# DMA transposes for three of four windows of the attention output, and later output projections, in a transformer layer on eight cores

### What does this kernel compute?

```python
x = layernorm(x + local_attention(x, W_qkv, rotary) @ W_out)        # x: (16, 2048, 1024)
wg, wu, wd = w_gate / 127, w_up / 127, w_down / 127                 # int32, hidden 3072
x = layernorm(x + (silu(x @ wg.T) * (x @ wu.T)) @ wd.T)
```

### Which lines change?

In tiles 1 to 7, the attention output of windows 0 to 2 is transposed by DMA (`turn_attn`, two halves of 512 features on SyncE's queue) instead of TensorE and ScalarE. The output projection of window w moves from the end of step 2w + 2 to the end of step 2w + 3, and its residual and norm on VectorE move with it. In the last tile the projection of window 2 comes ahead of that step's down projection. A half of `attn_tm` is written again only when its DMA transpose has landed, and a DMA transpose into `attn_fm` waits for the projection that read it. The banks of the projection, and the waits on them, are set anew. The last tile's six extra loads each get a wait on the count of finished PV groups. (Context cut; lines with only "..." mark what is left out.)

```diff
 V_BANKS_0 = [4, 5, 6, 7, 0, 1, 2, 3]
 D_BANK = [6, 7, 6, 7, 6, 7, 6, 7]
-O_BANK = [[7, 6], [7, 6], [7, 6], [6, 7]]
+def o_bank(t, w, half):
+    if w < 3 and t == 0 or w == 2 and t == NT - 1:
+        return 7 - half
+    return 6 + half
 def bank_of(t, i):
...
                     if p >= 2:
                         e.wait_ge(G["r2"], 8 * (t - 1) + p - 1)
                     return
-                if p == 2:
-                    e.wait_ge(G["r2"], 8 * (t - 1) + 1)
-                elif p >= 3:
-                    e.wait_ge(G["r1"], 8 * t + p - 2)
+                if p == 2 or p == 3:
+                    e.wait_ge(G["r2"], 8 * (t - 1) + p - 1)
+                elif p >= 4:
+                    e.wait_ge(G["r1"], 8 * t + p - 3 + (1 if p == 7 and t == NT - 1 else 0))
             def transp(t, w):
                 e.wait_ge(G["nrm"], 8 * t + 2 * w + 2 if t else 7 + w // 2)
...
                 mm.then_inc(G["t_mm"], 1)
             def outp(t, w):
-                e.wait_ge(G["t_ev"], 4 * t + w + 1)
-                if t == 0 and w == 0:
-                    e.wait_ge(G["wo"], 16 * 8)
+                if t == 0:
+                    e.wait_ge(G["t_ev"], w + 1)
+                    if w == 0:
+                        e.wait_ge(G["wo"], 16 * 8)
+                elif w == 3:
+                    e.wait_ge(G["t_ev"], t_count(t))
+                else:
+                    e.wait_ge(G["at_turn0"], 16 * (3 * (t - 1) + w + 1))
+                    e.wait_ge(G["at_turn1"], 16 * (3 * (t - 1) + w + 1))
                 for half in range(2):
                     if t == 0:
...
                             e.wait_ge(G["qk_ev"], 20 - half)
                         else:
                             e.wait_ge(G["r1"], 2 * w - 1 + half if w < 3 else 6 - half)
-                    elif w == 3 and half == 0:
-                        e.wait_ge(G["r1"], 8 * t + 6)
-                    elif t:
-                        e.wait_ge(G["r2"], 8 * (t - 1) + (2 * w + 2 + half if w < 3 else 8))
+                    elif w == 3 and t == NT - 1:
+                        e.wait_ge(G["r2"] if half else G["r1"], 8 * t if half else 8 * t + 6)
+                    elif w == 3:
+                        e.wait_ge(G["r1"], 8 * t + 5 + half)
+                    else:
+                        e.wait_ge(G["r2"], 8 * (t - 1) + 2 * w + 3 + half - (1 if w == 2 and t == NT - 1 else 0))
                     for f in range(DC):
-                        mm = e.matmul(out=bank(O_BANK[w][half]), lhsT=attn_fm[:, f * 128:(f + 1) * 128],
+                        mm = e.matmul(out=bank(o_bank(t, w, half)), lhsT=attn_fm[:, f * 128:(f + 1) * 128],
                                       rhs=wo[:, f * 1024 + half * 512:f * 1024 + (half + 1) * 512],
                                       start=(f == 0), stop=(f == DC - 1))
                     mm.then_inc(G["o_mm"], 1)
...
                 e.wait_ge(G["rope"], 8 * (t + 1))
                 for p in range(NPAIR):
                     if p:
-                        if p >= 3 and p % 2 == 1:
-                            e.wait_ge(G["t_ev"], 4 * t + (p - 3) // 2 + 1)
                         pv(t, p - 1)
                     scores(t, 2 * p)
                     if p == 0:
...
                         down(prev, 0, HC // 2, HC)
                         continue
                     scores(t, 2 * p + 1)
-                    if p % 2 == 0:
-                        w = (p - 2) // 2
+                    if p == 7 and t == NT - 1:
+                        outp(t, 2)
                         d_bank_free(t, p)
-                        down(prev, p, 0, HC // 2)
-                        transp(t, w)
-                        down(prev, p, HC // 2, HC)
-                        outp(t, w)
-                    else:
-                        d_bank_free(t, p)
-                        if p == 7 and t == NT - 1:
-                            down(prev, p, 0, 14)
-                            continue
-                        down(prev, p, 0, HC)
+                        down(prev, p, 0, 14)
+                        continue
+                    d_bank_free(t, p)
+                    down(prev, p, 0, HC)
+                    if p >= 3 and p % 2 == 1:
+                        outp(t, (p - 3) // 2)
                 pv(t, 7)
                 if t == NT - 1:
...
                                  bias=consts[:, 0:1], scale=consts[:, 5:6]).then_inc(G["exp"], 1)
             def t_out(t, w):
-                e.wait_ge(G["t_mm"], 4 * t + w + 1)
+                e.wait_ge(G["t_mm"], w + 1 if t == 0 else t_count(t))
                 e.copy(out=attn_fm[:], in_=tr16 if t else tr16_0[w % 2]).then_inc(G["t_ev"], 1)
             def ty_out(t, w):
...
                     exp(t, 2 * p)
                     exp(t, 2 * p + 1)
                     if p % 2 == 0 and p >= 2:
-                        if t:
-                            rstd_2(t - 1, (p - 2) // 2)
-                        t_out(t, (p - 2) // 2)
-                    elif p >= 3:
-                        rstd_1(t, (p - 3) // 2)
+                        rstd_2(t - 1, (p - 2) // 2)
+                    if p % 2 == 0 and p >= 4:
+                        rstd_1(t, (p - 4) // 2)
                 if nxt:
                     rstd_2(t - 1, 3)
                     qkv_out(t + 1, ORDER[0])
-                t_out(t, 3)
+                    t_out(t, 3)
+                    rstd_1(t, 2)
+                else:
+                    rstd_1(t, 2)
+                    t_out(t, 3)
                 if nxt:
                     qkv_out(t + 1, ORDER[1])
                     qkv_out(t + 1, ORDER[2])
...
                 e.reciprocal(out=recb.ap().unsqueeze(2), in_=pv3[:, :, 64:65]).then_inc(G["rec"], 1)
                 e.wait_ge(G["rec"], n + 1)
                 half = p % 2
+                if t and p >= 2:
+                    e.wait_ge(G[f"at_turn{half}"], 16 * (3 * (t - 1) + p // 2))
                 if t == 0:
                     g = p // 2
                     e.tensor_tensor(out=attn0_w[:, 2 * half:2 * half + 2, 256 * g:256 * g + 256].rearrange(
...
                     e.wait_ge(xt_ld[n % 2], 16 * max(1, n // 2))
                 xw = xt0[n - 2] if n in (2, 3) else xt[n % 2]
                 hs = slice(half * 512, (half + 1) * 512)
-                if t == 0 and w and half == 0:
+                if n and half == 0:
                     e.wait_ge(G["y"], n)
                 e.wait_ge(G["o_mm"], 2 * n + half + 1)
-                e.tensor_tensor(out=r1[:, hs], in0=bank(O_BANK[w][half]), in1=xw[:, hs],
+                e.tensor_tensor(out=r1[:, hs], in0=bank(o_bank(t, w, half)), in1=xw[:, hs],
                                 op=ALU.add).then_inc(G["r1"], 1)
                 e.wait_ge(G["r1"], 2 * n + half + 1)
                 e.bn_stats(out=st1[:, 6 * half:6 * half + 6], in_=r1[:, hs]).then_inc(G["bn1"], 1)
...
             for t in range(1, NT):
                 nxt = t + 1 < NT
                 for p in range(NPAIR):
-                    if p >= 3 and p % 2 == 1:
-                        res_1(t, (p - 3) // 2, 1)
+                    if p % 2 == 0 and p >= 4:
+                        res_1(t, (p - 4) // 2, 1)
                     if p:
                         norm_p(t, p - 1)
                     mask_p(t, 2 * p)
                     mask_p(t, 2 * p + 1)
                     if p == 4 and (t + 1) % TPS:
                         carry()
-                    if p % 2 == 0 and p >= 2 and t:
+                    if p % 2 == 0 and p >= 2:
                         final(t - 1, (p - 2) // 2)
-                    if p >= 3 and p % 2 == 1:
-                        y_norm(t, (p - 3) // 2)
+                    if p % 2 == 0 and p >= 4:
+                        y_norm(t, (p - 4) // 2)
                     if nxt or p < 7:
                         res_2(t - 1, p)
-                    if p % 2 == 0 and p >= 2:
-                        res_1(t, (p - 2) // 2, 0)
+                    if p % 2 == 1 and p >= 3:
+                        res_1(t, (p - 3) // 2, 0)
                 norm_p(t, 7)
+                res_1(t, 2, 1)
                 if nxt:
                     final(t - 1, 3)
+                y_norm(t, 2)
+                if nxt:
                     rope_cos(t + 1, 0)
                 else:
                     res_2(t - 1, 7)
...
                     e.wait_ge(G["qk_mm"], 16 * NT)
                     e.wait_ge(G["v_mm"], 8 * NT)
                     for i in range(6):
+                        e.wait_ge(G["pv_mm"], 8 * t + i + 1)
                         gx_load(i)
                 for hc in range(0 if nxt else 6, HC - 3):
                     gu_load(24 * t + hc + 3)
...
                 s, a, b = rows_of(t, w)
                 e.wait_ge(G["fin"], n + 1)
                 e.dma_start(out=out_tm[s, a:b, :], in_=r2[n % 2][:]).then_inc(out_st[n % 2], 16)
+            def turn_attn(t, w, half):
+                e.wait_ge(G["nrm"], 8 * t + 2 * w + half + 1)
+                if w and half == 0:
```

(27 more changed lines are left out.)

### What does the profiler show before the change?

How to read it: one execution, slowest core, us unless ns; L and a number is a source line. 1 busy time by engine, 2 the same in 40 slices (tenths; PEclk the granted TensorE clock), 3 DMA queues, 4 the chain that set the end, 5 groups by cost and what they waited for, 6 DMA issues and landing times.

```text
span 1577.9 us, 24287 instructions; the slowest of 8 cores (1571.8 to 1577.9 us)
## 1 busy us (share of the span) xinstructions
PE 1537.5 (97%) x9032; PEld 732.0 (46%) x9032; DVE 622.7 (39%) x1037; ACT 483.4 (31%) x700; POOL 215.1 (14%) x398
## 2 busy tenths in 40 slices
PE   6899999999999999999999999999999999999998
PEld 2444445444454444544445444554445444455443
DVE  0763136433373224622246222562326523264113
ACT  1542233322343223332233322433224322333110
POOL 7002110111101211011110111101110011110000
PEclk9999999999999999999999999999999999999999
DMA  9999993598925988269882798737986399727551
GB/s 153 203 198 150 149 137 84 85 172 150 152 58 103 175 151 134 60 125 172 141 130 69 126 173 141 121 75 129 173 133 107 74 154 167 128 60 134 83 92 54
DMA packets 103538, 200.17 MB, mean 127 GB/s; under 512 B 33664, under 2 KB 41984, under 8 KB 103424
## 3 DMA queue, kind: packets, MB, share of 16 engines
q0 software_dynamic: 62624, 157.31, 65.2%
q1 hardware_dynamic: 40800, 41.31, 8.5%
HBM read 316.81 MB, written 16.78 MB: 211 GB/s over the span
## 4 chain that ended last, share of the span: by engine, by line
PE 92%; DMA 4%; DVE 2%; issue 1%; ACT 1%; SPq 0%; DVEq 0%; POOL 0%; ACTq 0%; POOLq 0%
PE sc L493 40%; PE dn L403 21%; PE dn L450 6%; PE pvb L316 5%; PE dn L316 5%; PE dn L323 3%; PE pvb L323 2%; PE sc L364 2%; DMA gu<-wgu_d 2%; PE pvb L383 2%; PE sc L316 2%; PE pvb L428 1%; DMA wv<-wv_d 1%; PE sc L323 1%; PE sc L338 0%
## 5 line engine op out<-in xcount | busy, mean ns | idle before, releaser
L493 PE MATMUL sc<-y_fm,gu 128*128 128x512 bf16 (+2 forms) x2800 | 618.0, 377 | 5.0 <-DMA gu<-wgu_d 4.3
L493 PEld LDWEIGHTS sc<-y_fm,gu 128*128 128x128 bf16 x2800 | 272.0, 98 | 332.4 <-issue 10.1
L841 DVE TENSOR_TENSOR h_sb<-pt,sc 128x512 bf16<-128x512 bf16 x191 | 131.3, 688 | 641.7 <-PE sc L493 591.8
L403 PE MATMUL dn<-wd,h_sb 128*128 128x512 bf16 x1536 | 346.4, 379 | 0.0
L663 ACT ACTIVATE pt<-sc,consts 128x512 bf16<-128x512 f32 x191 | 131.2, 688 | 327.6 <-PE sc L493 327.5
L403 PEld LDWEIGHTS dn<-wd,h_sb 128*128 128x128 bf16 x1536 | 144.1, 98 | 167.6
L628 ACT ACTIVATE pt<-sc,consts 128x1024 f16<-128x1024 f32 x112 | 129.7, 1201 | 217.1 <-PE sc L364 217.0
L980 POOL DMA_DIRECT2D gu<-wgu_d x174 | 92.0, 529 | 672.2 <-PE sc L493 631.9
L450 PE MATMUL dn<-wo,attn_fm 128*128 128x512 f16 x512 | 115.7, 379 | 0.8 <-DVE r L801 0.4
L822 DVE SCALAR_TENSOR_TENSOR r<-dn,consts,y_tm 128x512 f32<-128x512 f32 x64 | 48.1, 751 | 125.6 <-PE dn L403 125.6
L967 POOL DMA_DIRECT2D qk<-wqk_d x96 | 53.4, 562 | 258.8 <-PE sc L316 179.2
(11 more groups left out here) (151 smaller groups left out, 1135.2 us busy)
## 6 DMA issues: line engine op xcount, KB each, us to landing
gu<-wgu_d POOLq DMA_DIRECT2D x174, 512.0 KB, 7.5
qk<-wqk_d POOLq DMA_DIRECT2D x96, 256.0 KB, 8.0
out_tm<-r SPq DMA_DIRECT2D x32, 512.0 KB, 2.7
rotb<-qraw SPq DMA_DIRECT2D x224, 64.0 KB, 6.0
xt<-x_tm POOLq DMA_DIRECT2D x30, 256.0 KB, 7.5
x<-x_fm POOLq DMA_DIRECT2D x14, 512.0 KB, 13.2
wd<-wgu_d POOLq DMA_DIRECT2D x12, 512.0 KB, 70.1
wd<-wd_d POOLq DMA_DIRECT2D x24, 256.0 KB, 10.6
```

The lines of the kernel that those rows point to most:

```text
L403: mm = e.matmul(out=bank(D_BANK[p]), lhsT=h_sb[:, hc * TILE + w * 128:hc * TILE + (w + 1) * 128], rhs=wd[:, hc * 1024 + half * 512:hc * 10 ...
L493: mm = e.matmul(out=bank(b0 + part)[:, w0 * 128:w1 * 128], lhsT=wt[:, part * 1024 + dc * 128:part * 1024 + (dc + 1) * 128], rhs=y_fm[:, dc ...
L841: e.tensor_tensor(out=h_sb[:, hc * TILE:(hc + 1) * TILE], in0=a_sb[hc % 2], in1=bank(gu_bank(t, hc) + 1), op=ALU.mult).then_inc(G["h"], 1)
```

### What were the times without the change?

| what | value |
|---|---|
| time, median of 3 runs (lowest to highest) | 1581.49 us (1580.32 to 1583.49) |
| the profiled execution's own time | 1579.64 us |
| its span on the slowest core | 1577.9 us |
| TensorE busy | 1537.5 us, 97% of the span |
| VectorE, ScalarE, GpSimd busy | 39%, 31%, 14% |
| granted TensorE clock, mean | 0.998 of full speed |
| chain that ended last | TensorE 92%, DMA 4%, VectorE 2%, ScalarE 1%, issue 1% |
| DMA queue of the weight loads / of stores and transposes | 65.2% / 8.5% of 16 engines' span |

### Faster or slower?

New time over old: 1.002, so close to no change.

The kernel became slower: 1585.13 us, median of 15 runs, against 1581.49 us before. The ratio is 1.002, 95% interval 1.0013 to 1.0028. The range of the prediction ended at 1586 us and held the time, but its direction was wrong.

What follows compares the result with a forecast made beforehand. TensorE, busy for 97% of the span, was taken to set the end. From 1581.5 us, 17 us of gain and 12 us of added wait gave 1576.5 us; predicted 1576 us, range 1563 to 1586.

Steps and rivals of the forecast that it cites:

- The collision: Last tile, step 6: six extra loads go out together with the transpose of the third window's second half, delaying its projection.
- the new waits on the PV counter: Last tile: they hold the extra loads back hardly at all, since a load ahead already waits until step 6.
- The step that failed: the cost: Last tile: half a transpose amid the burst, 15 to 20 us late from step start; TensorE waits some 12 us, once.
- The gain: Attention part of the changed tiles: 12.8 us from removed transposes plus about 4 us of TensorE waits, 17 us together.
- The removed transposes: 168 of 224 TensorE transposes of the attention output go; all took 17.1 us, so 12.8 us come back.
- The other term: Last window of each tile: of TensorE's 4.9 us waiting for the attention output, about 4 us come back.
- the projection's early place in the last step: Rival after the traces: in step 7 of the last tile this place makes the DMA transposes late; no chance given.
- the cores' transposes hold each other up: Rival after the traces: in the last tile the eight cores' DMA transposes delay each other whatever is loaded; no chance given.
- strongest way to slower: Transpose waits for the whole burst, 18 us or more; first windows' transposes cost about 1 us in seven tiles: about 1588 us.

### Why was the prediction wrong?

**The main cause of the outcome.** In the last of the seven changed tiles, six extra weight loads of 512 KB go out together just as the DMA transpose of the third window's second half is asked for. That transpose landed after 19.2 us instead of about 2.4, and TensorE stood still for 15.1 us on the slowest core (14.3 to 15.1 us on every core). With the bytes of those loads cut to a 32nd and nothing else changed, the wait was gone and the kernel took 1565.42 us against 1579.06 us before it (ratio 0.9916, 0.9896 to 0.9936). The stop and the slow projection right behind it cost 17.3 us, more than the 14 us that the change gains over seven tiles.

**The collision was foreseen, and its place was right.** The prediction held that the new waits on the PV counter would pace nothing, since the loads stand behind a token load that waits for the second window's residual, which the change moves to step 6. Taking these waits out left the ratio where it was (1.0021 against 1.002). It held that the projection would be due 7.5 us into step 6: it was ready at 1413.9 us, 7.5 us after 1406.44.

**The step that failed: the cost, mis-sized at 12 us.** The prediction took half a transpose amid the burst to land 15 to 20 us after the step's start, which with a projection due at 7.5 us is a wait of 7.5 to 12.5; its 12 is near the upper end. The half was asked for at 1409.5 us and landed at 1428.7, 22.3 us after the step's start at 1406.44. So the wait was 15.1 us. Two things behind it were not in the sum. After standing still, TensorE ran at a mean granted clock of 0.60, and the projection took 5.84 us instead of 3.62: 2.2 us more. And in the last tile ScalarE now computes the third window's norm, for which it waits for VectorE, before it copies out the fourth window's transpose, so that the last projection waits 1.8 us, where it waited 0.3: 1.5 us more. This term has nothing to do with the burst: with the loads cut to a 32nd it was still there (1.9 us). Together 18.8 us, not 12.

The Trainium skill, "DMA: Bandwidth & Descriptors", section "Queues, rings and completion order", says that each DMA engine takes its queues in turn, a packet at a time. The trace agrees so far: the transpose landed after 19.2 us, though its queue is another than the loads', and two of the loads asked for after it needed 22.4 us (median), so it was neither ahead of the burst nor behind all of it. From its issue to its landing the loads' queue took 95.9% of the DMA engines' time and the transposes' queue 6.8%.

**The gain, also mis-sized, at 17 us.** The removed transposes were priced at the busy time of their group, 17.1 us for 224, hence 12.8 us. That busy time counts 0.61 us for eight transposes, but the next matmuls start before they end: in the timeline of the kernel before, the eight that begin at 236.38 us are followed by the down projection at 236.83, 0.45 us later.

```profile
236.38 0.61 PE L428 MATMUL pvb<-id,attn_tm 128*128 128x128 f16 x8
236.83 2.75 PE L403 MATMUL dn<-wd,h_sb 128*128 128x512 bf16 x12
```

Twenty-one such groups are 9.4 us. The other term was a little low: of the 4.9 us that TensorE waited for the attention output, 0.2 stay, so 4.7 us came back and not 4. The two terms make 14 us. The first tile shows them: from its first scores to the matmul behind the remaining transpose were 65.56 us before and 63.26 after, 2.3 us less, of which three groups of 0.45 us are 1.35 and the wait, measured from start to start, 0.96. The kernel with the loads cut to a 32nd, which keeps the late copy but not the collision, was some 13 us below the one before (0.84%), which fits 14 less 1.5.

**The sum as the profiles have it**, slowest core against slowest core: from the first scores of the first such tile to those of the last one, 1152.2 us before and 1139.9 after, 12.3 us less; from there to the last down projections 156.8 and 172.5 us, 15.7 us more (the last tile's own three groups of transposes, 1.35 us, are taken off in this). The rest, 2.0 us, is in the opening and the tail, which the change does not touch, and differs from core to core. Forecast were 17 us less and 12 more, a net 5 us faster; with the sizes of the traces, 14 less and 18.8 more, it is 5 us slower, near the 3.6 us between the medians.

**The rivals.** That the projection's early place in the last step was to blame falls: with the burst put behind that projection the wait moved to the next DMA transpose that TensorE needed, that of `y`, at 9.2 to 13.2 us, and the kernel took 1582.41 us. That the cores' transposes hold each other up by themselves falls with the cut loads, where no wait was longer than 0.45 us. The prediction's strongest way to slower had two halves (added up they give 1589.5 us, where it said about 1588). The first, a transpose that waits 18 us or more, came in the last tile: it landed 19.2 us after it was asked for. The second, that the first window's transposes, which fall into each tile's opening loads, would cost a microsecond in each tile, had its condition but not its price: in each of the six earlier tiles an attention transpose landed only after 11.2 to 15.1 us, and VectorE waited 0.2 to 3.4 us for it before it could overwrite `attn_tm`, but TensorE on the slowest core waited for an attention transpose in the last tile alone.

**What stays open.** With one extra load per step the kernel was faster than before (ratio 0.9974, 0.9958 to 0.999), but one core still waited 12.7 us and another 6.4, while the other six waited under 4. The same few loads delay the transposes of some cores far more than those of others. There the transposes did not only stand behind load packets: between 1403 and 1407.6 us, 440 packets of their queue took 90.8% of the 16 DMA engines' time on the core that waited 12.7 us, and 544 took 14.1% on a core that waited 2.0 us. Why they were so slow, and whether traffic of other cores is behind it, was not settled.

### What carries over to other kernels?

A DMA transpose that is quick beside quiet DMA engines is not a fixed price: before TensorE is made to wait for one, look for every bulk load that is in flight at that moment, in the first and last rounds of a loop above all, and give the transpose a distance to its use that covers the load, or move the load. Look at who else waits for the transpose: the engine that may overwrite its source only when it has landed can pass the delay on. A wait meant to pace something paces only if nothing ahead of it in the same queue waits longer. Price a removed matmul group by the start of the next group, not by its busy time.

### What did the runs show of the hardware that was not expected?

A transpose can be late beside little traffic. Half a transpose landed after 2.4 us at best and after 19.2 us beside a burst of six loads. With one extra load per step, two loads were issued in the step of the third window's transposes; on one core these landed after 17 us, on four others the first half landed after 2.4 us and the second after 6 to 7.

A short stop of TensorE can cost almost as much again. With one extra load per step, core 2 waited only 1.98 us for the transpose, and then the projection took 5.30 us instead of 3.62. Stretches of that core: before, during and after that projection (us, busy us and count of each engine, granted TensorE clock, DMA share, GB/s).

```profile
1408.00:1411.30 3.30, 1.38 (x34) 1.03 (x32) 2.23 (x5) 2.04 (x2) 0.00 (x0) 1.00 1.05 223
1411.30:1416.60 5.30, 5.24 (x16) 2.09 (x18) 2.60 (x5) 0.25 (x1) 0.00 (x0) 0.68 0.32 77
1416.60:1421.00 4.40, 4.35 (x35) 2.15 (x33) 0.55 (x2) 0.00 (x0) 0.00 (x0) 1.00 0.01 4
```

The clock fell only after the wait had ended and TensorE was busy again (0.68 over the projection), and was back at full after it. The length of the stop alone does not decide it: in the same run core 4 waited 2.33 us at the same place, and its projection ran at full speed (3.61 us, granted clock 1.00). The Trainium skill, "TensorE: Matmul & The Clock Gate", Part 1, says that the throttled clock is the resting state and activity releases it, with 1.2 and 2.4 GHz as its two levels; the granted clock of 0.59 over the 15.1 us of standstill in the changed kernel, and 1.00 once the projection was done, agree with it. The fall on core 2, with TensorE busy again, is not explained by that sentence.
